# Causal attention on one Trainium2 core: 64-row matmuls in pairs, the attend with the probabilities stationary, sums from a column of ones

## The chip, the core and the metric

One NeuronCore of a Trainium2 chip. The metric is the device time of one execution in microseconds, the median of the runs shown. The engines are TensorE (PE; its weight loads are listed as PEld), VectorE (DVE), ScalarE (ACT), GpSimd (POOL) and SyncE (SP), which issues the DMAs.

## What is computed

A model of five layers runs over x of shape (128, 8192), which becomes h of shape (128 samples, 128 tokens, 64): a convolutional tokeniser with self-attention, attention with L1 distances, routed layers, a causal attention, and a mixture of eight experts. Each of the last four adds its result to h, from a layer norm of h. The causal attention is

```python
def _L1_attn_ref(x, Wq, bq, Wk, bk, Wv, bv, Wu, bu):
    b, t, e = x.shape
    h = Wq.shape[1] // e
    q = (x @ Wq + bq).reshape(b, t, h, e)
    k = (x @ Wk + bk).reshape(b, t, h, e)
    v = (x @ Wv + bv).reshape(b, t, h, e)
    scores = jnp.einsum('bihe,bjhe->bhij', q, k) / jnp.sqrt(jnp.asarray(e, jnp.float32))
    i = jnp.arange(t)[:, None]
    j = jnp.arange(t)[None, :]
    scores = jnp.where(j >= i, -jnp.inf, scores)
    scores = jnp.where(i == 0, 0.0, scores)
    att = jax.nn.softmax(scores, axis=-1)
    att = jnp.where(i == 0, 0.0, att)
    out = jnp.einsum('bhij,bjhe->bihe', att, v).reshape(b, t, h * e)
    return out @ Wu + bu
h = h + _L1_attn_ref(_layernorm(h, axis=-1), ...)
```

with b = 128, t = 128, e = 64 and 8 heads, in float32. A token attends to earlier ones only, and token 0 to none.

## The kernel before

`h` stays in SBUF with the tokens on the 128 partitions, and the layers run one after another over all 128 samples: `tokenise` (lines up to 410), `l1_attention` (to 930), `routed_layers` (to 1151), `causal_attention` (L1178 to L1420) and `experts`. The weights of the causal layer are loaded by DMAs during the layer ahead of it; in the stage itself no DMA is issued. Each stage ends with a block that clears its semaphores.

The causal stage takes samples t = 4n + b, in groups n of four (`CG`), b = 0 to 3. Each engine has a program of its own, with a function `step(n, slot, b)` that is called once per sample and that issues parts of several samples in a fixed order written by hand; semaphores join the engines. Two heads share one block of 128 partitions (a head pair, `HPAIRS` = 4).

- Two samples' normalised inputs stand on the two halves of the partitions. To keep them apart, `xpad` holds each with zeros in the other half (L1258, L1259), so that the projections of queries (L1376), keys (L1379) and values (L1410) are matmuls on all 128 rows with 512 moving columns. One head pair of queries and keys of a whole group is made per step, six samples ahead.
- `kpad` holds the keys of a head pair, again with zeros in the other half (VectorE L1280, ScalarE L1331), so that the scores of two heads are one matmul of 256 columns (L1355), two samples ahead.
- VectorE scales and masks the scores (L1268) and takes the negated maximum of each row (L1273). ScalarE makes eight exponentials of 128 x 128 (L1315), each with a sum along the row by the accumulator, which a second record reads out. That is one sample ahead of the transposes.
- VectorE inverts the sums (L1247), puts zero for token 0 (L1250) and multiplies the probabilities (L1252, `pr`). TensorE transposes eight heads (L1364), ScalarE copies them to `prT` (L1320).
- The attend (L1402) has the values of a head as the stationary operand (64 columns, so two heads go to the two halves of the output's partitions) and the transposed probabilities moving, and gives the output with the head's channels on the partitions. ScalarE copies it to `outT` (L1308).
- Once per group the output projection (L1388) makes four samples at once, with the channels on the partitions; ScalarE adds the bias (L1336), TensorE transposes back (L1394), VectorE adds two parts to h (L1287, L1289).
- The layer norm of group n+3 is VectorE's in steps b = 2 and 3 (helpers at L80 to L94) with a power on GpSimd (L99).

All eight PSUM banks are in use: 0 and 1 for projections, 2 and 3 for scores, 4 and 5 for transposed probabilities, 6 for the attend, 7 for inputs and outputs. TensorE's order in a step, in three of its lines:

```python
if there(t + 2):        # scores of t+2
    ...
if there(t):            # transposes of t, which wait for the normalisation
    pe.wait_ge(s.norm, t + 1)
```

and then queries and keys, the group's output projection (b = 0) or transposes (b = 1), the attend of t, the values of t+4 and the input of group n+3.

## Time and profile before

| what | us |
| --- | --- |
| median of 3 runs | 6238.59 (6235.87 to 6238.65) |
| the profiled execution | 6238.5, its span 6236.7 |
| TensorE matmuls busy in the span | 5962.5 (96%) |
| VectorE busy | 5405.5 (87%) |
| ScalarE busy | 5121.9 (82%) |
| GpSimd busy | 223.7 (4%) |
| granted TensorE clock, mean | 0.987 |
| causal stage, first memset to last addition | 4968.92 to 5926.34 |

Times in the trace are microseconds from the start of the span. A float32 matmul is two records of TensorE, with a weight load each; a transpose is one. The end of a matmul record is modelled, and records overlap, so the distance between two starts says what a matmul costs in a stream. "Idle before" in brackets is the time that the engine stood still ahead of a row, with what ended it. The granted clock is 1.00 at 2.4 GHz and 0.50 at 1.2 GHz.

### The profile page before, as it was taken

To read this page: it belongs to the slowest core of one execution; us is meant where nothing else is said; L and a number is where in the kernel's file an instruction comes from. 1 tells how busy PE (TensorE), PEld (TensorE's weight loads), DVE (VectorE), ACT (ScalarE), POOL (GpSimd) and SP (SyncE) were. 2 spreads that over 40 slices of the span, in tenths; PEclk is the share of its full clock that TensorE was granted. 3 is DMA by queue.
4 is the path that set the end of the run, shared out by engine and by line. 5 is a ranking of instruction groups with operands and counts; after the bars stand their busy time and mean duration, and the time that the engine had idled before them with its cause. 6 is when DMAs were issued, how large, how long until landed. Compare 5 with 4: busy or idle time off the path is not lost. (4 is left out here: it accounts for less than half of the span.)

```text
span 6236.7 us, 128812 instructions
## 1 busy us (share of the span) xinstructions
PE 5962.5 (96%) x48340; PEld 2576.8 (41%) x48360; DVE 5405.5 (87%) x9422; ACT 5121.9 (82%) x7455; POOL 223.7 (4%) x212
## 2 busy tenths in 40 slices
PE   8979999999999999999999999999998799999989
PEld 4543333333333333333333333333333566666633
DVE  5549999999999999999999999999997588888776
ACT  2229999999999999999999999999996488888844
POOL 0000000000000000000000000000000300000010
PEclk9989999999999999999999999999999999999989
DMA  5311111111111111111111111111111000000000
GB/s 107 68 23 32 32 32 32 34 34 32 32 32 34 34 32 32 33 34 32 32 32 33 34 32 32 32 34 34 32 32 52 0 1 0 0 0 0 1 11 17
DMA packets 194152, 180.99 MB, mean 29 GB/s; under 512 B 43458, under 2 KB 176802, under 8 KB 184226
## 3 DMA queue, kind: packets, MB, share of 16 engines
q1 hardware_dynamic: 193570, 172.92, 11.0%
q8 instruction: 403, 6.60, 0.4%
q14 instruction: 179, 1.47, 0.1%
HBM read 88.93 MB, written 71.30 MB: 26 GB/s over the span
## 5 line engine op out<-in xcount | busy, mean ns | idle before, releaser
L832 ACT ACTIVATE l_tiles<-l_qs,l_nxh 128x1024 f32<-128x1024 f32 x3584 | 3783.1, 1138 | 298.3 <-PE banks L862 270.0
L862 PE MATMUL banks<-l_tiles,l_window 128*32 128x512 f32 x32768 | 3604.2, 594 | 64.9 <-ACT l_tiles L832 40.0
L776 DVE TENSOR_SCALAR l_tiles<-l_qs,l_xT 128x1024 f32<-128x1024 f32 x4608 | 3188.9, 745 | 173.4 <-PE banks L862 170.4
L862 PEld LDWEIGHTS banks<-l_tiles,l_window 128*32 128x32 f32 x32768 | 1019.1, 110 | 2454.2 <-issue 2217.8
L1315 ACT ACTIVATE ca_pr<-ca_sc,ca_nmax 128x128 f32<-128x128 f32 x1024 | 396.0, 389 | 2.4
L1355 PE MATMUL banks<-ca_kpad,ca_q 128*128 128x256 f32 x1024 | 242.2, 379 | 0.6 <-issue 0.6
L99 POOL TENSOR_TENSOR l_ln_rstd<-l_ln_var,l_ln_minus_half 128x2 f32<-128x2 f32 x64 | 81.1, 1267 | 4166.0 <-DVE l_ln_var L733 4166.0
L683 DVE SCALAR_TENSOR_TENSOR banks<-banks,l_xterm,l_terms 128x128 f32<-128x128 f32 x768 | 222.1, 349 | 4.4 <-PE banks L862 4.4
L1355 PEld LDWEIGHTS banks<-ca_kpad,ca_q 128*128 128x128 f32 x1024 | 192.1, 190 | 67.3 <-issue 47.5
L701 DVE TENSOR_TENSOR l_a<-l_a,l_den 128x512 f32<-128x512 f32 x256 | 175.1, 684 | 44.0 <-issue 44.0
L1268 DVE SCALAR_TENSOR_TENSOR ca_sc<-banks,caw_mask 128x1024 f32<-128x1024 f32 x128 | 156.1, 1219 | 51.8 <-PE banks L1355 51.8
L874 PEld LDWEIGHTS banks<-l1w_ident,l_a 128*128 128x128 f32 x1024 | 107.5, 141 | 216.5 <-issue 213.8
L1315 ACT ACTIVATION_READ_ACCUMULATOR ca_pr<-ca_sc,ca_nmax 128x1 f32 x1024 | 191.8, 187 | 0.0
L261 DVE TENSOR_REDUCE tok_h1raw<-banks 128x64 f32<-128x512 f32 x128 | 86.9, 689 | 112.9 <-PE banks L359 108.5
L797 ACT ACTIVATE l_a<-banks 128x512 f32<-128x512 f32 x256 | 149.0, 582 | 42.8 <-DVE banks L683 42.8
L1331 ACT ACTIVATE ca_kpad<-banks,caw_bqk 64x512 f32<-64x512 f32 x128 | 87.3, 682 | 109.0 <-DVE ca_kpad L1280 109.0
L690 DVE TENSOR_REDUCE l_den<-l_a 128x4 f32<-128x516 f32 x256 | 174.7, 682 | 0.7 <-ACT l_a L797 0.7
L874 PE MATMUL banks<-l1w_ident,l_a 128*128 128x128 f32 x1024 | 167.9, 286 | 1.9 <-DVE l_a L701 1.9
L1252 DVE TENSOR_TENSOR ca_pr<-ca_pr,ca_tot 128x1024 f32<-128x1024 f32 x128 | 156.8, 1225 | 4.4
L1273 DVE TENSOR_REDUCE ca_nmax<-ca_sc 128x8 f32<-128x1024 f32 x128 | 156.1, 1220 | 4.4
L674 DVE TENSOR_TENSOR l_v<-banks,l1w_bv 128x1024 f32<-128x1024 f32 x128 | 154.0, 1203 | 0.0
L1364 PE MATMUL banks<-caw_ident,ca_pr 128*128 128x128 f32 x1024 | 136.2, 277 | 17.5 <-DVE ca_pr L1252 17.5
(262 smaller groups left out, 5594.0 us busy)
## 6 DMA issues: line engine op xcount, KB each, us to landing
l_bounce<-l_a SPq DMA_DIRECT2D x1024, 64.0 KB, 2.0
l_eT<-l_bounce SPq DMA_DIRECT2D x256, 256.0 KB, 3.1
tok_taps<-tok_h SPq DMA_DIRECT2D x192, 64.0 KB, 2.0
tok_xin<-in_x_rows_dram SPq DMA_DIRECT2D x32, 255.9 KB, 7.2
tok_xin<-in_x_rows_dram SPq DMA_DIRECT2D x16, 256.0 KB, 6.2
out_dram<-h SPq DMA_DIRECT2D x16, 256.0 KB, 2.6
rtw_wr<-in_rt_wr_dram SPq DMA_DIRECT2D x1, 2064.0 KB
exw_select_f<-in_ex_select_dram SPq DMA_DIRECT2D x1, 1024.0 KB, 7.5
```

The costliest lines, as they stand in the source:

```text
L683: nc.vector.scalar_tensor_tensor(out=logits, in0=logits, scalar=xterm[:, bank, c:c + 1], in1=terms[:, c // 2], op0=ALU.subtract, op1=ALU.add)\
L690: nc.vector.tensor_reduce(den[:, slot, :], a[:, slot, :, 0:T + 1], AX.X, ALU.add).then_inc(s.total, 1)
L701: nc.vector.tensor_tensor(e, e, spread(den[:, slot, :], 2, T), ALU.mult).then_inc(s.norm, 1)
L776: nc.vector.tensor_scalar(tiles[:, m, c, :], qs[:, j, :], xT[:, j, key:key + 1], 0.0, ALU.subtract, ALU.max).then_inc(s.tile_vector, 1)
L832: nc.scalar.activation(tiles[:, m, c, :], qs[:, j, :], ACT.Abs, scale=0.5, bias=nxh[:, j, key:key + 1]).then_inc(s.tile_scalar, 1)
L862: mm = nc.tensor.matmul(PS[32 * c:32 * c + 32, bank % 2, :], window[:, hh, BANK_QUADS - 1 - kq:BANK_QUADS - 1 - kq + 32], tiles[:, m, :, h ...
L874: mm = nc.tensor.transpose(PS[:, 2, c * T:(c + 1) * T], a[:, slot, c, 0:T], ident[:])
L1252: nc.vector.tensor_tensor(pr[:, b % 2], pr[:, b % 2], spread(tot[:, b % 2], 2, TOK), ALU.mult)\
L1268: nc.vector.scalar_tensor_tensor(out=sc[:, b % 2], in0=PS[:, 2:4, :].rearrange("p a (h t) -> p (a h) t", t=TOK), scalar=D ** -0.5, in1=spr ...
L1273: nc.vector.tensor_reduce(nmax[:, b % 2], sc[:, b % 2], AX.X, ALU.max, negate=True)\
L1315: last = nc.scalar.activation(pr[:, e, c, :], sc[:, e, c, :], ACT.Exp, bias=nmax[:, e, c:c + 1], accum_out=tot[:, e, c:c + 1])
L1355: mm = nc.tensor.matmul(PS[:, 2 + hp // 2, (hp % 2) * 2 * TOK:(hp % 2 + 1) * 2 * TOK], q[:, kslot, hp, kb, :], kpad[:, kslot, hp, kb].rear ...
```

## The change

`causal_attention` is written anew, and one constant is added; the other layers and the layouts of the inputs stay.

- `xpad` and `kpad` go. A sample's input stands on 64 rows of `xT`, a head's queries and keys on 64 rows of `q` and `k`. Queries, keys, values and scores are matmuls on 64 rows, issued in turn for the upper and the lower rows, with outputs in two PSUM banks.
- The queries are scaled as they are copied, so the masking is an addition. The maximum stays.
- The exponentials have no accumulator. `v` has 65 columns per head, the last always 1.0, set by one memset at the start.
- The attend has a head's transposed probabilities as the stationary operand (128 columns) and its 65 columns of values moving. Tokens are on the partitions of the result, and its column 64 is the row's sum. VectorE inverts the sums and divides the result (`o`), which is then transposed (four transposes), copied (`oT`) and projected (four matmuls of 64 columns), once per sample. The update of h is one addition; the output bias is made a row by a matmul at the start and added to h per group.
- The eight exponentials of a sample are split in two halves around the copy of the preceding sample's output. The normalisation works a group nearer to its use.

The core of the diff; lines taken away are those of the function above:

```diff
+        xT = p.sb("xT", [P, 2, CG // 2, TOK])
+        q = p.sb("q", [P, 2, HPAIRS, 2, CG // 2, TOK])
+        k = p.sb("k", [P, 2, HPAIRS, 2, CG // 2, TOK])
+        v = p.sb("v", [P, 2, CG, HEADS, D + 1])
...
+        QK_AHEAD = CG + 1
...
+        def qk_at(n, slot, b):
+
+            return (n + 1, 1 - slot, b + 1) if b < CG - 1 else (n + 2, slot, 0)
...
+                nc.gpsimd.memset(v[:], 1.0).then_inc(s.ones_set, 1)
...
+                def normalise(t, n, b):
+                    dve.wait_ge(s.o_psum, t)
+                    dve.wait_ge(s.norm, count(t - 1))
+                    sums = PS[:, 6:8, :].rearrange("p a (c w) -> p (a c) w", w=TOK)
+                    nc.vector.reciprocal(rinv[:], sums[:, :, D]).then_inc(s.rinv, 1)
+                    dve.wait_ge(s.rinv, t)
+                    dve.wait_ge(s.oT_psum, count(t - 1))
+                    nc.vector.scalar_tensor_tensor(
+                        out=o[:], in0=sums[:, :, 0:D], scalar=later[:, 0:1], in1=spread(rinv[:], 2, D), op0=ALU.mult, op1=ALU.mult).then_inc(s.norm, 1)
 
                 def step(n, slot, b):
                     t = CG * n + b
+                    if there(t - 1):
+                        normalise(t, n, b)
+                    if there(t + 1):
+                        e = (b + 1) % 2
+                        dve.wait_ge(s.scores, t + 2)
+                        dve.wait_ge(s.exp, count(t))
+                        nc.vector.tensor_tensor(sc[:, e], PS[:, 2:4, :].rearrange("p a (h t) -> p (a h) t", t=TOK),
+                                                spread(mask[:], 1, HEADS), ALU.add).then_inc(s.masked, 1)
+                        dve.wait_ge(s.masked, t + 2)
+                        nc.vector.tensor_reduce(nmax[:, e], sc[:, e], AX.X, ALU.max, negate=True).then_inc(s.nmax, 1)
+                    if there(t - 1):
+                        dve.wait_ge(s.u_psum, t)
+                        dve.wait_ge(s.biased, n if b == 0 else n + 1)
+                        ht = h[:, bass.ds(t - 1, 1), :].rearrange("p o d -> p (o d)")
+                        nc.vector.tensor_tensor(ht, ht, PS[:, 7, 0:D], ALU.add).then_inc(s.added, 1)
+                    if there(CG * (n + 1)) and b % 2 == 1:
+                        m = b // 2
+                        dve.wait_ge(s.v_psum, 2 * (n + 1) + m + 1)
+                        dve.wait_ge(s.o_psum, count(CG * n))
+                        nc.vector.tensor_tensor(
+                            v[:, 1 - slot, 2 * m:2 * m + 2, :, 0:D], PS[:, 0:2, :].rearrange("p a (h w) -> p a h w", w=D),
+                            spread(bv[:].rearrange("p (h w) -> p h w", w=D), 1, 2), ALU.add).then_inc(s.v, 1)
+                    if there(CG * (n + 2)):
...
+                            nc.vector.tensor_tensor(hf, hf, spread(bu_row[:], 1, CG), ALU.add).then_inc(s.biased, 1)
+                            dve.wait_ge(s.x_psum, f)
+                            layer_norm_end(dve, nc, f, ln, s)
+                        if b == 2:
+                            dve.wait_ge(s.x_psum, f + 1)
+                            dve.wait_ge(s.v_psum, count(2 * (f - 1)))
+                            nc.vector.tensor_copy(xT[:, slot].rearrange("p a t -> p (a t)"), PS[:, 0, 0:CG // 2 * TOK])\
+                                .then_inc(s.xT, 1)
...
+                def exponentials(t, b, heads):
+                    e = b % 2
+                    for c in heads:
+                        last = nc.scalar.activation(pr[:, e, c, :], sc[:, e, c, :], ACT.Exp, bias=nmax[:, e, c:c + 1])
+                    last.then_inc(s.exp, 1) if heads[-1] == HEADS - 1 else None
 
                 def step(n, slot, b):
                     t = CG * n + b
                     if there(t - 1):
+                        act.wait_ge(s.prT_psum, t)
+                        act.wait_ge(s.o_psum, count(t - 1))
                         nc.scalar.activation(prT[:], PS[:, 4:6, :].rearrange("p a (h t) -> p (a h) t", t=TOK),
                                              ACT.Copy).then_inc(s.prT, 1)
+                    if there(t + QK_AHEAD):
+                        group, kslot, hp = qk_at(n, slot, b)
+                        act.wait_ge(s.qk_psum, t + QK_AHEAD + 1)
+                        act.wait_ge(s.scores, count(CG * (group - 1)))
+                        made = PS[:, 0:2, :].rearrange("p b (w m t) -> p w b m t", w=2, t=TOK)
+                        nc.scalar.activation(q[:, kslot, hp], made[:, 0], ACT.Identity, bias=bqk[:, 0, hp:hp + 1],
+                                             scale=D ** -0.5).then_inc(s.q, 1)
+                        nc.scalar.activation(k[:, kslot, hp], made[:, 1], ACT.Identity, bias=bqk[:, 1, hp:hp + 1])\
+                            .then_inc(s.k, 1)
+                    if there(t):
+                        act.wait_ge(s.nmax, t + 1)
+                        act.wait_ge(s.prT_psum, count(t - 1))
+                        exponentials(t, b, range(0, HEADS // 2))
+                    if there(t - 1):
+                        act.wait_ge(s.oT_psum, t)
+                        act.wait_ge(s.u_psum, count(t - 1))
+                        nc.scalar.activation(oT[:].rearrange("p a t -> p (a t)"), PS[:, 6, :], ACT.Copy).then_inc(s.oT, 1)
+                    if there(t):
+                        exponentials(t, b, range(HEADS // 2, HEADS))
...
+                    if there(t - 1):
+                        pe.wait_ge(s.exp, t)
+                        pe.wait_ge(s.prT, count(t - 1))
+                        for c in range(HEADS):
+                            mm = nc.tensor.transpose(PS[:, 4 + c // 4, (c % 4) * TOK:(c % 4 + 1) * TOK],
+                                                     pr[:, (b + 1) % 2, c, :], ident[:])
+                        mm.then_inc(s.prT_psum, 1)
+                    if there(t + QK_AHEAD):
+                        group, kslot, hp = qk_at(n, slot, b)
+                        pe.wait_ge(s.xT, count(group + 1))
+                        pe.wait_ge(s.k, count(t + QK_AHEAD))
+                        pe.wait_ge(s.v, count(2 * n + (2, 2, 3, 3)[b]))
+                        for which in range(2):
+                            for a in range(2):
+                                rows = slice(64 * a, 64 * a + 64)
+                                mm = nc.tensor.matmul(PS[:, a, 256 * which:256 * (which + 1)],
+                                                      wqk[rows, which, hp * P:(hp + 1) * P],
+                                                      xT[rows, kslot].rearrange("p m t -> p (m t)"), start=True, stop=True)
+                        mm.then_inc(s.qk_psum, 1)
+                    if there(t - 1):
+                        vslot, vb = (slot, b - 1) if b else (1 - slot, CG - 1)
+                        pe.wait_ge(s.prT, t)
+                        pe.wait_ge(s.v, 2 * n + (0, 1, 1, 2)[b])
+                        pe.wait_ge(s.added, count(t - 1))
+                        pe.wait_ge(s.oT, count(t - 1))
+                        for c in range(HEADS):
+                            mm = nc.tensor.matmul(PS[:, 6 + c // 4, (c % 4) * TOK:(c % 4) * TOK + D + 1],
+                                                  prT[:, HEAD_ORDER.index(c), :], v[:, vslot, vb, c, :],
+                                                  start=True, stop=True)
+                        mm.then_inc(s.o_psum, 1)
+                    if there(t + 1):
+                        kslot, kb = (slot, b + 1) if b < CG - 1 else (1 - slot, 0)
+                        pe.wait_ge(s.k, CG * (n + 1) if b < CG - 1 else CG * (n + 2))
+                        pe.wait_ge(s.masked, t + 1)
                         for hp in range(HPAIRS):
+                            for a in range(2):
+                                rows = slice(64 * a, 64 * a + 64)
+                                mm = nc.tensor.matmul(PS[:, 2 + a, hp * TOK:(hp + 1) * TOK],
+                                                      q[rows, kslot, hp, kb % 2, kb // 2, :],
+                                                      k[rows, kslot, hp, kb % 2, kb // 2, :], start=True, stop=True)
                         mm.then_inc(s.scores, 1)
+                    if there(t - 1):
+                        pe.wait_ge(s.norm, t)
                         for hp in range(HPAIRS):
+                            mm = nc.tensor.transpose(PS[:, 6, hp * TOK:(hp + 1) * TOK],
+                                                     o[:, 2 * hp:2 * hp + 2, :].rearrange("p a w -> p (a w)"), ident[:])
+                        mm.then_inc(s.oT_psum, 1)
+                    if there(CG * (n + 1)) and b % 2 == 1:
+                        m = b // 2
+                        pe.wait_ge(s.xT, n + 2)
+                        pe.wait_ge(s.k, t + QK_AHEAD + 1 if there(t + QK_AHEAD) else SAMPLES)
+                        for a in range(2):
+                            rows = slice(64 * a, 64 * a + 64)
+                            mm = nc.tensor.matmul(PS[:, a, :], xT[rows, 1 - slot, m, :], wv[rows, :], start=True, stop=True)
+                        mm.then_inc(s.v_psum, 1)
+                    if there(CG * (n + 2)) and b == 2:
+                        pe.wait_ge(s.ln_done, n + 3)
+                        pe.wait_ge(s.k, count(t + QK_AHEAD + 1))
                         for m in range(CG // 2):
+                            mm = nc.tensor.transpose(PS[:, 0, m * P:(m + 1) * P],
                                                      ln.xn[:, 2 * m:2 * m + 2, :].rearrange("p b w -> p (b w)"), ident[:])
                         mm.then_inc(s.x_psum, 1)
+                    if there(t - 1):
+                        pe.wait_ge(s.oT, t)
+                        for hp in range(HPAIRS):
+                            mm = nc.tensor.matmul(PS[:, 7, 0:D], oT[:, hp, :], wu[:, hp, :], start=(hp == 0),
+                                                  stop=(hp == HPAIRS - 1))
+                        mm.then_inc(s.u_psum, 1)
```

## Rows read from the trace of the kernel before

**Rows 1.** Busy us by stretch (PE, PEld, DVE, ACT, POOL), then PEclk, DMA, GB/s

```profile
5030.00:5890.00 860.00, 842.44 (x4971) 544.30 (x4970) 743.62 (x1129) 735.52 (x2426) 29.19 (x29) 1.00 0.00 0
```

**Rows 2.** Who waited for whom, 5030 to 5890: total us, times, longest

```profile
ACT ca_kpad L1331 <- DVE ca_kpad L1280: 99.6, 119, 1.0
```

**Rows 3.** Order in time, TensorE, one sample: start, us, instruction

```profile
5525.37 1.89 PE L1355 MATMUL banks<-ca_kpad,ca_q 128*128 128x256 f32 x8
5527.10 1.04 PE L1364 MATMUL banks<-caw_ident,ca_pr 128*128 128x128 f32 x8
5527.97 1.02 PE L1376 MATMUL banks<-ca_xpad,caw_wqk 128*128 128x512 f32 x2
5528.83 1.02 PE L1379 MATMUL banks<-ca_xpad,caw_wqk 128*128 128x512 f32 x2
...
5531.55 1.04 PE L1402 MATMUL banks<-ca_prT,ca_v 128*64 128x128 f32 x16
5532.52 1.12 PE L1410 MATMUL banks<-caw_wv,ca_xpad 128*128 128x512 f32 x2
```

**Rows 4.** Order in time, TensorE: the first and the last transposes of probabilities

```profile
5011.10 1.04 PE L1364 MATMUL banks<-caw_ident,ca_pr 128*128 128x128 f32 x8
...
5914.09 1.97 PE L1364 MATMUL banks<-caw_ident,ca_pr 128*128 128x128 f32 x8
```

**Rows 5.** Order in time, ScalarE: copy of an output, then exponentials

```profile
5524.81 0.60 ACT L1308 ACTIVATE ca_outT<-banks 128x512 f32<-128x512 f32 x1
5525.44 0.40 ACT L1315 ACTIVATE ca_pr<-ca_sc,ca_nmax 128x128 f32<-128x128 f32 x1
5525.74 0.19 ACT L1315 ACTIVATION_READ_ACCUMULATOR ca_pr<-ca_sc,ca_nmax 128x1 f32 x1
5525.84 0.39 ACT L1315 ACTIVATE ca_pr<-ca_sc,ca_nmax 128x128 f32<-128x128 f32 x1
```

**Rows 6.** Order in time, TensorE and its loads, earlier attention's values on 64 rows

```profile
3026.69 1.99 PE L903 MATMUL banks<-l1w_wv,l_xT 64*128 64x512 f32 x8
3028.61 0.49 PE L894 MATMUL banks<-l_xT,l_qsum 128*128 128x128 f32 x2
...
3026.69 0.30 PEld L903 LDWEIGHTS banks<-l1w_wv,l_xT 64*128 64x128 f32 x4 [0.17 <-issue]
```

**Rows 7.** Order in time, TensorE, routed layers: their output

```profile
4873.26 1.89 PE L1144 MATMUL banks<-rtw_wo,rt_hid 128*128 128x64 f32 x16
```

**Rows 8.** Order in time, a handoff chain of the causal stage

```profile
5518.81 1.01 POOL L99 TENSOR_TENSOR ca_ln_rstd<-ca_ln_var,ca_ln_minus_half 128x4 f32<-128x4 f32 x1 [27.75 <-DVE ca_ln_var L89]
5519.14 1.23 DVE L1252 TENSOR_TENSOR ca_pr<-ca_pr,ca_tot 128x1024 f32<-128x1024 f32 x1
...
5520.42 1.09 PE L1364 MATMUL banks<-caw_ident,ca_pr 128*128 128x128 f32 x8 [0.56 <-DVE ca_pr L1252]
...
5521.55 1.02 ACT L1320 ACTIVATE ca_prT<-banks 128x1024 f32<-128x1024 f32 x1
```

**Rows 9.** Groups of VectorE by shape, and one line (durations min/median/max)

```profile
L1264 DVE TENSOR_TENSOR ca_v<-banks,caw_bv 128x512 f32<-128x512 f32 x128 | 88.0, 687 | 46.7 <-PE banks L1410 45.6
...
L1247 DVE RECIPROCAL ca_tot<-ca_tot 128x8 f32<-128x8 f32 x128 | 24.4, 190 | 2.7 <-ACT ca_pr L1315 2.7
...
L294 DVE SCALAR_TENSOR_TENSOR tok_h<-banks,tok_gamma,tok_h 128x512 f32<-128x512 f32 x16 | 12.0, 751 | 8.7 <-PE banks L399 8.7
...
L94 DVE TENSOR_TENSOR rt_ln_xn<-rt_ln_xc,rt_ln_rstd x16: 783/790/858, 4816.0 to 4949.4; 128x512 f32<-128x512 f32 x16
```

**Rows 10.** Order in time, the stage's start (a memset) and its last addition

```profile
4969.85 6.93 POOL L1232 MEMSET ca_kpad<- 128x8192 f32 x1
...
5925.92 0.42 DVE L1289 TENSOR_TENSOR h<-h,banks 128x256 f32<-128x256 f32 x1
```

**Rows 11.** Order in time, TensorE near the stage's end, and busy time by stretch

```profile
5906.41 1.09 PE L1402 MATMUL banks<-ca_prT,ca_v 128*64 128x128 f32 x16 [1.44 <-ACT ca_prT L1320]
...
5908.00:5925.00 17.00, 12.19 (x59) 7.75 (x60) 2.25 (x4) 7.03 (x22) 0.00 (x0) 0.50 0.01 1
```

197 lines of the change are left out of this document (35 added, 162 removed).

## The prediction, made before the change was run

> **What bounds the kernel now.** I read the busy time by stretch first. In the steady part of the causal stage TensorE is busy 842 of 860 us at full clock, VectorE 744, ScalarE 736 [rows 1]. Nothing outside this stage is touched, and the next stage starts when its last addition is done. The waits come second: the longest outside GpSimd is ScalarE's, 100 us for VectorE's half of the keys [rows 2]. The other two engines have such room to wait and TensorE has not, so TensorE is the bound. Third, its order within a sample [rows 3]: scores start at 5525.37 and the transposes at 5527.10 (1.73), those take 0.87 to the next start, the projection of the queries 0.86 (the keys' as much), the attend 0.97. Fourth, the pace: the first group of eight transposes starts at 5011.10, the last at 5914.09 [rows 4]; 903.0 us over 127 samples are 7.11 us each. By [rows 1] that is 6.97 of TensorE, 6.15 of VectorE, 6.08 of ScalarE.
>
> **The change on TensorE.** Prices are start to start, at full clock.
> - Scores: four matmuls of 256 columns become eight of 128 on 64 rows, in pairs. Do such pairs overlap? The value projection of the earlier attention shows it: four 64-row matmuls of 512 columns, eight records, last 1.92 us to the next group's start, though one such matmul on all rows, two records, already takes 0.86 (5527.97 to 5528.83, [rows 3]) and four would take 3.4. Its first four weight loads fit in 0.30 us, so loads overlap too [rows 6]. Two groups of rows thus halve the time: scores 0.86 for 1.73.
> - Queries and keys: 0.86 for 1.72. Values: one pair of 512 columns per two samples, 0.43 for 0.86.
> - Going from 64-row to full matmuls costs something: 1.92 against 4 x 0.43 = 1.72 is 0.2 us, of which I put 0.1 before and 0.1 behind the group; 0.3 is the upper end, with a first load of 0.107 that nothing hides. There are 2.5 such groups per sample.
> - Attend: the probabilities become the stationary operand, 128 columns wide, and 65 columns of values move. The nearest row is the routed output, eight matmuls of 64 moving columns, 16 records in 1.89 us [rows 7]; eight transposes take 0.87 to the next start, 0.109 each, and end at 1.04, so one record lasts 0.28 [rows 3]; the output's records then start every (1.89 - 0.28)/15 = 0.107 us, as often as the transposes', though they move half the columns. So the weight load sets the pace and moving few columns saves nothing. Eight matmuls: 1.71 for 0.97.
> - Output: four transposes (0.43) and four matmuls of 64 columns, eight records (0.86), per sample, for one projection and four transposes per group of four.
>
> Sum: transposes 0.86, queries and keys 0.86, attend 1.71, scores 0.86, transposes of the output 0.43, values 0.43, normalised input 0.05, projection 0.86 = 6.06, and 2.5 x 0.2 to 0.3 for the changes of mode: 6.6 to 6.8 against 6.97. So TensorE wins little: what the pairs give, the attend and the per-sample output take back.
>
> The Trainium skill has a rule against this attend (TensorEngine Tiling (Array Packing), When to Use Tiling): where the moving operand has at most 64 columns, swap operands and tile columns, which is the form of the kernel before. This trace agrees: the form before makes the same product in 1.04 us [rows 3], the routed output's form needs 1.89. With it the chain below would be some 0.9 shorter, 7.05, and the time near 6220.
>
> **On the other two.** VectorE loses the 1.23 us normalisation of the probabilities [rows 8], the half of the keys and half of the output additions. It gets a reciprocal of eight numbers, 0.19, and the division of 512 sums read from PSUM: 0.69 by the value addition, 0.75 by a scalar_tensor_tensor of that size on PSUM; I take 0.75 [rows 9]. With mask and maximum at 1.22 each and the values at 1.22 per two samples, as 1024 elements take [rows 8], and norm and additions near 1.0, it has 5.0 per sample. ScalarE drops eight accumulator reads: an exponential starts 0.40 us after the last one, its read 0.30 after it [rows 5], so without the read I take 0.30 (ends: 0.29, and 0.39, the whole record). Its copies stay, so it has 6.08 less 8 x 0.10, near 5.2 without the output's bias too. By totals every engine gains, and the stage would be shorter.
>
> **The path that sets the end.** The new order closes a ring within one sample. TensorE transposes the probabilities of t-1 only when ScalarE has finished their exponentials; ScalarE then copies, TensorE attends, VectorE divides, TensorE transposes the output, ScalarE copies it, and only behind that copy in ScalarE's order stand the last four exponentials of t, for which the next transposes wait. Before, the exponentials stood a sample ahead of the transposes, with the normalisation between, and such a ring had two samples to close in. In time from the start of the transposes:
> - 8 transposes that waited: 1.09; handoff 0.05 (VectorE ends at 5520.37, TensorE starts at 5520.42) [rows 8]: 1.14
> - copy to SBUF 1.00 (1.02 in the row) and handoff: 2.19
> - attend, 1.89 and 0.1 for a first load that nothing hides: 4.18
> - handoff, reciprocal 0.19, handoff 0.04, division 0.75: 5.21
> - handoff; 4 transposes, 3 x 0.107 + 0.28 = 0.60, and 0.05 for having waited: 5.91
> - handoff; copy of the output, 0.60 [rows 5]: 6.56
> - four exponentials, 3 x 0.30 + 0.39, starting 0.09 before the copy's record ends, as an exponential does behind an accumulator read [rows 5]: 7.76; handoff: about 7.8.
>
> Beside the ring, all hidden: queries and keys (TensorE, 1.1 to 2.0), their two copies and the first four exponentials (ScalarE, 2.1 to 4.6, then idle until 5.96), scores (4.2 to 5.06, just clear of 5.26, no room for 0.86 more), mask and maximum (VectorE, 5.3 to 7.7), values, and the output projection (6.61 to 7.7). The update of h waits for that projection and stands on VectorE ahead of the addition of the values, which comes on odd samples: 7.75 + 0.2 + 1.2 = 9.2, that is 1.4 into the next sample. But the next projection of queries and keys needs the banks that this addition reads. So on even samples it starts at 1.44, not 1.1, ends at 2.4, and attends 0.3 later. The whole chain shifts with it. Mean: 7.8 + 0.15 = 7.95. The layer norm's last part on VectorE (with GpSimd's power of 1.01 within, [rows 8]) ends some 3.7 into a sample, ahead of the division at 4.2: hidden, at 0.5 from not being so.
>
> **Ends.** The memsets shrink: 8192 zeros took 6.93 us [rows 10], so 4160 ones take 3.5, and those of the padded inputs go too (1024 elements, 0.87 at that rate): -4.3. The ramp to the first transposes had 34 us from the end of the memset. It loses a round of queries and keys and the normalisation, five rounds of 2.7 and the rest come to about 28.5: -5.5. Behind the last transposes before: 5926.34 - 5914.09 = 12.25 [rows 4, 10]; new, at low clock, 11.7: -0.5. Bias row and scaled bias run beside the memset: 0. No transfer is added.
>
> **Sum.** 127 x (7.95 - 7.11) = +106.7, less 10.3: **+96 us**. The profiled execution took 6238.5 (span 6236.7), 0.1 from the median of the runs. Prediction: 6335 us.
>
> Bounds of this case: with division 0.69, attend 1.89, no 0.05 for having waited, exponentials 0.29 apart and no delay on even samples the ring is 7.5, which gives 6278. With division 0.86 (the longest 512-element operation with a broadcast operand, median 0.79 [rows 9]) and 0.1 for each of nine handoffs it is 8.5, which gives 6405. Its own range, ends not all at once: 6285 to 6395.
>
> **Rivals.**
> - *The ring is not what binds; TensorE is.* Then a sample is TensorE's own 6.8 us: 127 x -0.31 - 10 = -50, 6189 us; **faster**. For it: all engines' totals fall, and scores and projections do overlap the waits. Against it: no operation of the ring can start before the one ahead of it. It decides where the ring falls below 7.19 us (7.11 and 10.3/127); I get 7.8, and the exponentials behind the copy are 1.2 of that. Chance 0.07.
> - *The two meet*, ring and TensorE both near 7.2: 6238. 0.04.
> - *Pairs of 128 columns don't overlap*, as the pair shown has 512 columns per load and a load is about as long as these matmuls (0.107). Scores take 1.72, end at 5.9, and the output's transposes wait for them, not for the division: 0.85 x 127 = +108, 6443 us. The four loads in 0.30 us speak against it. 0.10.
> - *The clock falls.* In the last samples of before TensorE stood idle for 1.44 us ahead of an attend, in a stretch with little else for it, and from 5908 on the granted clock was 0.50 (1.2 GHz, half of the 2.4) [rows 11], and eight transposes took 1.97 [rows 4]. Then TensorE's parts of the ring grow by 0.9 + 1.6 + 0.5 = 3.0, some 380 us over the whole stage: 6715. Against it: the new sample leaves TensorE no gap over 0.9 us. Chance 0.05.
>
> **How the numbers follow.** The forecast has 0.74, the rivals 0.07, 0.04, 0.10, 0.05. The range starts a little below the forecast's lower bound, at 6275, and reaches up to the third rival, 6445; left out are 0.16 and the tails. A measurement of this kernel can tell about 0.2% (12 us) from nothing. Slower: 0.74 + 0.10 + 0.05 = 0.89, faster 0.07, same 0.04.
>
> **What would show it.** Right: first to last transposes of probabilities near 1010 us; before them TensorE idle about 0.3 us for an exponential; ScalarE idle over 1 us per sample for the output's transposes; queries and keys late on even samples behind the value addition; granted clock 1.00. The attend's 16 records at 0.107 apart, eight pair records of the scores in about 1.0 us. Wrong: TensorE without waits and a sample below 7.2 us; scores over 1.5 us; exponentials still 0.39 apart; clock below 1.

## The result, and the profile after

The kernel after the change takes **6377.4 us** (median of 4 runs, 6377.1 to 6379.0), before it 6238.5 on the same chip: the ratio is 1.022, 95% interval 1.021 to 1.024. It is slower, by 139 us. The forecast was 6335 (6275 to 6445). Its profiled execution has a span of 6375.6 us.

Busy time by stretch (columns as in [rows 1]) and the waits, both in the steady part of the causal stage of the kernel after:

```profile
5030.00:6040.00 1010.00, 911.42 (x7641) 727.33 (x7640) 598.94 (x908) 635.04 (x1469) 32.20 (x29) 1.00 0.00 0
```

```profile
DVE ca_rinv L1255 <- PE banks L1388: 299.5, 113, 3.7
ACT ca_oT L1347 <- PE banks L1406: 151.4, 113, 1.5
ACT ca_prT L1329 <- PE banks L1366: 140.2, 114, 1.3
PEld banks L1427 <- ACT ca_oT L1347: 88.9, 113, 0.9
PEld banks L1377 <- DVE ca_v L1282: 54.3, 56, 1.1
```

Against [rows 1] TensorE went from 98% busy to 90%, VectorE from 86 to 59, ScalarE from 86 to 63, and yet the stage is longer. Per sample, VectorE and ScalarE have less to do than before (4.9 and 5.2 us for 6.2 and 6.1). TensorE has not: 90% of the 8.23 us that a sample now takes in this stretch is 7.43, and 98% of the 7.19 before was 7.04. Against [rows 2], where one wait of 100 us stood out, each engine now waits for the next one on a cycle: VectorE's reciprocal for TensorE's attend (L1388), ScalarE's copy of the output for its transposes (L1406), the copy of the transposed probabilities for L1366, the projection for ScalarE. That is how a chain of handoffs looks in the waits: all engines have time, and each of these handoffs is waited for about once a sample.

The order in time of two samples that follow each other, VectorE's norm and all loads but those of the scores left out:

```profile
5540.30 0.97 PEld L1399 LDWEIGHTS banks<-ca_k,ca_q 64*128 64x128 f32 x16
5540.30 1.16 PE L1399 MATMUL banks<-ca_k,ca_q 64*128 64x128 f32 x16
5540.41 0.21 DVE L1255 RECIPROCAL ca_rinv<-banks 128x8 f32<-128x8 f32 x1 [2.81 <-PE banks L1388]
5540.65 0.75 DVE L1258 SCALAR_TENSOR_TENSOR ca_o<-banks,caw_later,ca_rinv 128x512 f32<-128x512 f32 x1
...
5541.46 0.66 PE L1406 MATMUL banks<-caw_ident,ca_o 128*128 128x128 f32 x4
...
5542.05 1.13 PE L1415 MATMUL banks<-caw_wv,ca_xT 64*128 64x512 f32 x4
5542.15 0.60 ACT L1347 ACTIVATE ca_oT<-banks 128x512 f32<-128x512 f32 x1 [1.51 <-PE banks L1406]
5542.65 1.26 ACT L1321 ACTIVATE ca_pr<-ca_sc,ca_nmax 128x128 f32<-128x128 f32 x4
...
5543.10 1.10 PE L1427 MATMUL banks<-caw_wu,ca_oT 128*128 128x64 f32 x8
...
5544.05 1.04 PE L1366 MATMUL banks<-caw_ident,ca_pr 128*128 128x128 f32 x8
5544.44 0.22 DVE L1277 TENSOR_TENSOR h<-h,banks 128x64 f32 x1 [0.45 <-PE banks L1427]
5544.64 1.22 DVE L1282 TENSOR_TENSOR ca_v<-banks,caw_bv 128x1024 f32<-128x1024 f32 x1
5545.13 1.02 ACT L1329 ACTIVATE ca_prT<-banks 128x1024 f32<-128x1024 f32 x1 [1.22 <-PE banks L1366]
...
5545.91 1.14 PE L1377 MATMUL banks<-ca_xT,caw_wqk 64*128 64x256 f32 x8 [0.82 <-DVE ca_v L1282]
...
5546.98 2.00 PE L1388 MATMUL banks<-ca_v,ca_prT 128*128 128x65 f32 x16
...
5552.57 1.09 PE L1366 MATMUL banks<-caw_ident,ca_pr 128*128 128x128 f32 x8
5552.66 0.22 DVE L1277 TENSOR_TENSOR h<-h,banks 128x64 f32 x1
...
5553.60 1.14 PE L1377 MATMUL banks<-ca_xT,caw_wqk 64*128 64x256 f32 x8
```

The ring can be followed by eye: attend, 5540.41, 5540.65, 5541.46, 5542.15, 5542.65, and next transposes. On a sample with value matmuls (L1415) the last link is another one. The exponentials end at 5543.91, but TensorE has started its output projection at 5543.10, behind the value matmuls, and reaches the transposes at 5544.05. The sample from 5544.05 to 5552.57 takes 8.52: its projection of queries and keys starts only at 5545.91, 1.86 into it, behind the value addition L1282. The one from 5552.57 starts it at 1.03 and takes 7.88. So it goes on: 7.88 or 8.03, and 8.44 to 8.53 on every second sample.

The first and the last group of transposes, the start of the stage and its last addition, as in [rows 4, 10]:

```profile
4967.80 0.10 POOL L1236 MEMSET ca_ln_minus_half<- 128x4 f32 x1 [17.75 <-SPq L1233]
4967.83 3.56 POOL L1237 MEMSET ca_v<- 128x4160 f32 x1
...
5008.50 1.97 PE L1366 MATMUL banks<-caw_ident,ca_pr 128*128 128x128 f32 x8 [1.98 <-ACT ca_pr L1321]
...
6054.43 1.91 PE L1366 MATMUL banks<-caw_ident,ca_pr 128*128 128x128 f32 x8
...
6066.03 0.22 DVE L1277 TENSOR_TENSOR h<-h,banks 128x64 f32<-128x64 f32 x1 [3.87 <-PE banks L1427]
```

That is 1045.9/127 = 8.24 us per sample for 7.11: +142.9. From the first memset to the first transposes it takes 40.7 us, before 42.2 (from 4968.92); from the last transposes to the end 11.8 for 12.3. The stage begins 1.1 us earlier, and 1 us more is won behind it: 142.9 - 1.5 - 0.4 - 1.1 - 1.0 = 139.

### The profile page after: what moved, and what is told of

Same layout as the page of the kernel before. It is cut to its first block and busy times, and to the rows that moved or that the text cites. A ratio compares the mean times of both kernels' runs of the same rounds, so it can differ in the third digit from the quotient of the medians.

```text
span 6375.6 us, 133609 instructions
## 1 busy us (share of the span) xinstructions
PE 6019.1 (94%) x51030; PEld 2762.6 (43%) x51050; DVE 5239.2 (82%) x9168; ACT 5001.0 (78%) x6399; POOL 222.7 (3%) x211
## 3 DMA queue, kind: packets, MB, share of 16 engines
q14 instruction: 176, 1.44, 0.1%
## 5 line engine op out<-in xcount | busy, mean ns | idle before, releaser
L1321 ACT ACTIVATE ca_pr<-ca_sc,ca_nmax 128x128 f32<-128x128 f32 x1024 | 324.1, 392 | 0.0
L1255 DVE RECIPROCAL ca_rinv<-banks 128x8 f32<-128x8 f32 x128 | 26.5, 207 | 351.0 <-PE banks L1388 351.0
L1388 PE MATMUL banks<-ca_v,ca_prT 128*128 128x65 f32 x2048 | 256.8, 279 | 14.8 <-ACT ca_prT L1329 13.2
L1388 PEld LDWEIGHTS banks<-ca_v,ca_prT 128*128 128x128 f32 x2048 | 239.9, 193 | 60.5 <-issue 37.8
L1329 ACT ACTIVATE ca_prT<-banks 128x1024 f32<-128x1024 f32 x128 | 131.0, 1023 | 159.2 <-PE banks L1366 159.2
L1347 ACT ACTIVATE ca_oT<-banks 128x512 f32<-128x512 f32 x128 | 76.4, 597 | 184.0 <-PE banks L1406 184.0
L1377 PE MATMUL banks<-ca_xT,caw_wqk 64*128 64x256 f32 x1024 | 151.8, 416 | 52.6 <-DVE ca_v L1282 48.7
L1427 PE MATMUL banks<-caw_wu,ca_oT 128*128 128x64 f32 x1024 | 143.2, 283 | 38.8 <-ACT ca_oT L1347 38.8
L1269 DVE TENSOR_TENSOR ca_sc<-banks,caw_mask 128x1024 f32<-128x1024 f32 x128 | 156.8, 1225 | 19.6 <-PE banks L1399 8.7
L1427 PEld LDWEIGHTS banks<-caw_wu,ca_oT 128*128 128x128 f32 x1024 | 125.5, 193 | 102.0 <-ACT ca_oT L1347 102.0
```

The lines of the kernel that those rows point to most:

```text
L1269: nc.vector.tensor_tensor(sc[:, e], PS[:, 2:4, :].rearrange("p a (h t) -> p (a h) t", t=TOK), spread(mask[:], 1, HEADS), ALU.add).then_inc ...
L1321: last = nc.scalar.activation(pr[:, e, c, :], sc[:, e, c, :], ACT.Exp, bias=nmax[:, e, c:c + 1])
L1377: mm = nc.tensor.matmul(PS[:, a, 256 * which:256 * (which + 1)], wqk[rows, which, hp * P:(hp + 1) * P], xT[rows, kslot].rearrange("p m t - ...
L1388: mm = nc.tensor.matmul(PS[:, 6 + c // 4, (c % 4) * TOK:(c % 4) * TOK + D + 1], prT[:, HEAD_ORDER.index(c), :], v[:, vslot, vb, c, :], sta ...
L1427: mm = nc.tensor.matmul(PS[:, 7, 0:D], oT[:, hp, :], wu[:, hp, :], start=(hp == 0), stop=(hp == HPAIRS - 1))
```

## Experiments

Ratios are against the kernel before in the same session. "A sample" is the mean over 100 samples of the steady part (8.23 in the kernel after, 7.19 in the one before). The intervals of e1, e4 and e11 lie largely over that of the kernel after, so these medians do not tell the kernels apart, and the samples in the traces decide.

| run | us | ratio, 95% interval | a sample | clock of the span |
|---|---|---|---|---|
| after | 6377.4 | 1.022 [1.021, 1.024] | 8.23 | 0.985 |
| e1 no reciprocal | 6372.5 | 1.021 [1.019, 1.023] | 8.14 | 0.984 |
| e2 half of the scores | 6437.2 | 1.031 [1.030, 1.033] | 8.52 | 0.973 |
| e3 values first | 6346.1 | 1.017 [1.015, 1.018] | 7.92 | 0.985 |
| e4 exponentials first | 6368.0 | 1.020 [1.019, 1.022] | 8.09 | 0.984 |
| e5 pairs alone | 6117.4 | 0.980 [0.978, 0.982] | 6.22 | 0.985 |
| e6 projection later | 6396.5 | 1.025 [1.023, 1.027] | 8.49 | 0.972 |
| e7 attend 33 columns | 6422.9 | 1.029 [1.027, 1.031] | 8.46 | 0.977 |
| e8 update ahead of norm | 6283.3 | 1.006 [1.005, 1.008] | 7.49 | 0.985 |
| e9 values stationary | 6266.2 | 1.004 [1.003, 1.005] | 7.33 | 0.987 |
| e10 both | 6219.0 | 0.996 [0.995, 0.998] | 7.03 | 0.986 |
| e11 scores twice | 6387.0 | 1.024 [1.022, 1.025] | 8.23 | 0.985 |

**Is it the ring? One link shorter.** It leaves out the reciprocal: all sums are taken as 1.

```diff
+                nc.vector.memset(rinv[:], 1.0).then_inc(s.rinv, 1)
...
-                    nc.vector.reciprocal(rinv[:], sums[:, :, D]).then_inc(s.rinv, 1)
```

> The kernel after, without the reciprocal of the sums (0.21 us and a handoff of 0.03 on VectorE); the attend's result is multiplied by 1 instead of divided. Ring theory: the reciprocal lies on the ring of every sample, so 0.25 x 127 = 32 us go, 6345 us. Rival, TensorE sets the pace: no TensorE work goes, so 0, 6377 us.

A sample is 0.09 shorter, where the link and its handoff had 0.24. The median is 5 us lower, which is within the noise; neither theory gave this. The order of TensorE and VectorE in this run says why:

```profile
5541.10 1.16 PE L1399 MATMUL banks<-ca_k,ca_q 64*128 64x128 f32 x16
5542.19 0.66 PE L1406 MATMUL banks<-caw_ident,ca_o 128*128 128x128 f32 x4
```

```profile
5541.20 0.75 DVE L1258 SCALAR_TENSOR_TENSOR ca_o<-banks,caw_later,ca_rinv 128x512 f32<-128x512 f32 x1 [2.80 <-PE banks L1388]
```

The division ends at 5541.95, but the transposes of the output wait behind the scores until 5542.19. Scores take 1.09 to the next start, reciprocal and division with their handoffs 1.16 (5540.30 to 5541.46 after): two links in parallel, 0.07 apart, so to shorten one of them alone is worth at most about that.

**TensorE's work off the ring.** Heads of two pairs get no scores; they keep old ones.

```diff
-                        for hp in range(HPAIRS):
+                        for hp in range(0, HPAIRS, 2):
```

> The kernel after, with half of the score matmuls left out (four of eight heads per sample; their scores are what the bank held). Rival, TensorE sets the pace: 8 of 16 records at 0.107 in pairs are 0.43 us per sample, so -55 us, 6322 us. Ring theory: the scores run beside the reciprocal and the division, so about 0 (-5 to 0), 6372 to 6377 us.

It became slower, 6437, which neither theory had. Three samples of four are as they were (7.88, 8.52, 8.44), so the work itself was free, as the ring says. The fourth takes 9.25 for 8.03, because the granted clock falls to 0.50 for 3.4 us, once every 34 us. That is about half of the 60 us; another 17 are lost in the last five samples, which run at 0.50 throughout and take 11.35 us and more each (last row, columns as in [rows 1]). TensorE of this run:

```profile
5522.80 0.66 PE L1406 MATMUL banks<-caw_ident,ca_o 128*128 128x128 f32 x4 [0.53 <-DVE ca_o L1258]
5524.14 1.17 PE L1427 MATMUL banks<-caw_wu,ca_oT 128*128 128x64 f32 x8 [0.69 <-ACT ca_oT L1347]
5525.30 1.97 PE L1366 MATMUL banks<-caw_ident,ca_pr 128*128 128x128 f32 x8
...
6056.00:6110.00 54.00, 45.29 (x203) 38.68 (x203) 16.59 (x23) 17.96 (x45) 0.00 (x0) 0.50 0.00 1
```

Eight transposes take 1.97 in place of 1.09. Whether it is the missing work was tried by giving it back: the same two pairs' scores are made twice (the other two stay left out).

```diff
-                        for hp in range(0, HPAIRS, 2):
+                        for hp in (0, 0, 2, 2):
```

> The kernel with half of the scores left out (every fourth sample 9.25 us, granted clock 0.50 for 3.4 us in it, 6437 us in all), and in it the scores of the four heads that are made are made twice, into the same places, so that TensorE has its old amount of work and nobody waits for more. The scores of the other four heads stay left out. Theory one, that the clock fell for the amount of TensorE's work: every fourth sample is 8.03 again, granted clock 1.00, 6377 us. Theory two, that it fell for something else (the data of the stale heads, the place of the gaps): 6437 again.

Every sample has its old length again (8.03, 8.52, 7.88, 8.44), the mean is 8.23, and the clock is 1.00 through the steady part. The profiled execution took 6381.3; the median is 6387, 10 us above the kernel after, which is not clear of noise. So the stale data of the other heads was not the cause. The work given back also fills the place in the sample from which it was taken, so whether its amount or its place keeps the clock up is not separated.

**The hold-up of every second sample.** VectorE adds the values ahead of the update of h.

```diff
                     if there(t - 1):
-                        dve.wait_ge(s.u_psum, t)
...
                             spread(bv[:].rearrange("p (h w) -> p h w", w=D), 1, 2), ALU.add).then_inc(s.v, 1)
+                    if there(t - 1):
+                        dve.wait_ge(s.u_psum, t)
```

> The kernel after, with VectorE's addition of the values (odd samples) ahead of the update of h. Ring theory with a hold-up at the banks of the projections: the addition no longer waits for the output projection, the next queries and keys start some 0.55 us earlier on even samples, which fall from 8.5 to 7.9 us; 64 x 0.6 = -38 us, 6339 us. Rival, the long even samples come from something else (a change of mode on TensorE, the later copies of queries and keys): 0, 6377 us.

It took 6346, near the first expectation (6339). Queries and keys start at 1.13 into that sample, not 1.86, and the samples are 7.79 to 8.03, without the long ones.

```profile
5544.49 1.08 PE L1366 MATMUL banks<-caw_ident,ca_pr 128*128 128x128 f32 x8
5545.48 0.21 DVE L1284 TENSOR_TENSOR h<-h,banks 128x64 f32 x1
5545.62 0.73 PEld L1377 LDWEIGHTS banks<-ca_xT,caw_wqk 64*128 64x128 f32 x8 [0.28 <-DVE ca_v L1277]
```

**The exponentials in the ring.** ScalarE makes all eight ahead of its copy of the output.

```diff
-                        exponentials(t, b, range(0, HEADS // 2))
+                        exponentials(t, b, range(HEADS))
...
-                    if there(t):
-                        exponentials(t, b, range(HEADS // 2, HEADS))
```

> The kernel after, with all eight exponentials ahead of ScalarE's copy of the output. Ring theory: the exponentials leave the ring, but in TensorE's order the next transposes stand behind the output projection, which still waits for that copy; so 0.25 us go on the samples without value matmuls and nothing on the others: 64 x 0.25 = -16 us, 6361 us. Rival, the four exponentials behind the copy cost their whole 1.2 us per sample: about -150 us, 6225 us. Rival, TensorE sets the pace: 0.

It took 6368.0, 9 us less than after, within the noise; the samples show the gain. Those without value matmuls are 0.22 shorter (8.30 for 8.52) and the others 0.05, as the first expectation has it. The transposes no longer wait for exponentials, but the output projection stands ahead of them on TensorE and waits for the same copy:

```profile
5550.31 0.60 ACT L1347 ACTIVATE ca_oT<-banks 128x512 f32<-128x512 f32 x1
...
5550.96 1.10 PE L1425 MATMUL banks<-caw_wu,ca_oT 128*128 128x64 f32 x8 [0.47 <-ACT ca_oT L1347]
5551.90 1.04 PE L1364 MATMUL banks<-caw_ident,ca_pr 128*128 128x128 f32 x8
```

From the copy's start to the next transposes it is 1.59, and 1.81 after (5550.76 to 5552.57, with 1.27 of exponentials in it). The ring closes over another link. So the projection has to leave it too. The next kernel does both: exponentials first, and the output projection of t-2 behind the transposes of t-1, with its update of h ahead of the division. The attend's wait for an update of h, which the kernel after has too, now waits for this one.

```diff
+                    if there(t - 2):
+                        pe.wait_ge(s.oT, t - 1)
+                        for hp in range(HPAIRS):
+                            mm = nc.tensor.matmul(PS[:, 7, 0:D], oT[:, hp, :], wu[:, hp, :], start=(hp == 0),
+                                                  stop=(hp == HPAIRS - 1))
+                        mm.then_inc(s.u_psum, 1)
```

> The kernel after with the ring opened: all exponentials ahead of the copy of the output, and the output projection one sample later, behind the next transposes; the update of h a sample later too. No work is left out. Ring theory: the transposes of t no longer wait for the output of t-1, TensorE's own 6.8 us (or ScalarE's chain near 7) sets the pace, 7.1 for 8.24: 127 x -1.14 = -145 us, 6232 us, no faster than the kernel before. Rival, TensorE's own work sets the pace of the kernel after: 6377 us stays. Rival, the ring shrinks only by the exponentials seen on it (0.3 us): 6340 us.

It was slower than the kernel after, 6396, and its trace shows two things that cost the time, a wait and a low clock. The attend waits for the update of h (the attend writes the bank that the update reads), and the update stands on VectorE behind the norm's last part and GpSimd's root:

```profile
5500.06 2.85 PE L1392 MATMUL banks<-ca_v,ca_prT 128*128 128x65 f32 x16 [1.44 <-DVE h L1267]
5502.84 2.08 PE L1403 MATMUL banks<-ca_k,ca_q 64*128 64x128 f32 x16
```

Behind that idle time of 1.44 us the clock is 0.50 for 6.8 us, and the sample takes 10.7 to 11.4 us. None of the three expectations came: the samples without norm or values do take 6.89, but the update's place was in none of them. The next kernel moves the update, behind the value addition and ahead of the norm.

```diff
-                    if there(t - 2):
-                        dve.wait_ge(s.u_psum, t - 1)
...
+                    if there(t - 1):
+                        dve.wait_ge(s.u_psum, t)
```

> The kernel with the projection one sample later, and in it VectorE's update of h moved from behind the last part of the norm to ahead of it (and behind the value addition). In the one stretch of that kernel at full clock, four samples took 6.89, 8.04, 8.41 and 8.00 us; in two of them the attend waited 1.44 and 0.34 us for that update. Theory one, that these waits are what is left beside the value matmuls, and that the clock fell behind the 1.44 us: the four become about 6.9, 7.7, 7.0 and 8.0, mean 7.4, at full clock all through; 127 x (7.4 - 8.24) = -106, 6270 us. Theory two, that the waits are the cause of the length but not of the clock: the clock still falls once in every four samples and takes back some 3 us each time: 6270 + 95 = 6365. Theory three, that another wait stands behind the one removed: 6396 as it was.

It took 6283.3, the clock is 1.00 through the steady part, and the samples are 6.90, 7.66, 6.93, 8.45: theory one, with 7.49 for the expected 7.4. This kernel computes all that the one after the change does, by the same operations, 94 us faster (0.985). With the wait gone the clock stays up, so in this order it was the wait that let it fall. The steady stretch has TensorE busy 96% of the time:

```profile
5030.00:5800.00 770.00, 741.21 (x6434) 611.37 (x6432) 502.17 (x770) 536.03 (x1235) 27.78 (x25) 1.00 0.00 0
```

96% of 7.49 is 7.21 us per sample, more than the 7.04 of the kernel before. So with the ring open TensorE's own work is what is left, and the kernel is still 0.6% slower than the one before.

**The attend's price.** First, half of its columns are left out: the first 32 values of each head are not made, the other 32 and the sum are.

```diff
-                            mm = nc.tensor.matmul(PS[:, 6 + c // 4, (c % 4) * TOK:(c % 4) * TOK + D + 1],
-                                                  prT[:, HEAD_ORDER.index(c), :], v[:, vslot, vb, c, :],
+                            mm = nc.tensor.matmul(PS[:, 6 + c // 4, (c % 4) * TOK + 32:(c % 4) * TOK + D + 1],
+                                                  prT[:, HEAD_ORDER.index(c), :], v[:, vslot, vb, c, 32:D + 1],
```

> The kernel after, the attend with 33 of its 65 moving columns (half of each head's values is left out, the sum stays). If the loads of 128 columns set its pace, as the 0.107 us from record to record say: 0, 6377 us. If the moving columns set it: 16 x 0.027 = 0.43 us per sample on the ring, -55 us, 6322 us. A third way: less TensorE activity lets the clock fall, as it did with half of the scores, and the time rises.

The group takes what it took with 65 columns:

```profile
5513.12 2.00 PE L1388 MATMUL banks<-ca_v,ca_prT 128*128 128x33 f32 x16
```

Samples at full clock are 7.85, 8.50, 8.01, 8.41, mean 8.19: the first expectation, for the pace. But here too the clock falls in places, 0.96 in the mean of 5060 to 5990, and the time is 6423, which is the third expectation. In the first 290 us of the steady part it did not fall:

```profile
5030.00:5320.00 290.00, 263.34 (x2219) 210.65 (x2216) 174.01 (x265) 184.02 (x425) 8.89 (x8) 1.00 0.00 0
```

Then the attend in the form of the kernel before. The sum is left out, and the reciprocal is of ones.

```diff
-                            mm = nc.tensor.matmul(PS[:, 6 + c // 4, (c % 4) * TOK:(c % 4) * TOK + D + 1],
-                                                  prT[:, HEAD_ORDER.index(c), :], v[:, vslot, vb, c, :],
+                            mm = nc.tensor.matmul(PS[64 * (c % 2):64 * (c % 2) + 64, 6, (c // 2) * TOK:(c // 2 + 1) * TOK],
+                                                  v[:, vslot, vb, c, 0:D], prT[:, HEAD_ORDER.index(c), :],
...
-                    nc.vector.reciprocal(rinv[:], sums[:, :, D]).then_inc(s.rinv, 1)
+                    nc.vector.reciprocal(rinv[:], v[:, 0, 0, :, D]).then_inc(s.rinv, 1)
```

> The kernel after with the attend in the form of the kernel before: the values (64 columns) are loaded on alternating halves of the columns and the probabilities (128 columns) move. The sum by the column of ones is left out, the reciprocal is taken of eight ones, and the product stands transposed where the division reads it, so that only the time is of interest. All that follows keeps its size. Ring theory: the attend takes 0.97 where it took 1.90, each sample gets 0.93 shorter, 127 x 0.93 = 118, 6259 us. Rule of the skill (few moving columns: swap the operands): the same number, the form alone is worth 118. Rival one, another chain takes over: scores, norm and both copies of ScalarE end as before, so that at most 0.4 per sample is won: 6326. Rival two, the clock: with 0.93 us less work per sample TensorE's granted clock falls in every fourth sample or so, as with half of the scores left out, which gives back 60 to 100 us: 6320 to 6360.

```profile
5505.06 1.09 PE L1387 MATMUL banks<-ca_prT,ca_v 128*64 128x128 f32 x16
5506.09 1.16 PE L1398 MATMUL banks<-ca_k,ca_q 64*128 64x128 f32 x16
```

1.03 to the next start for 1.93; a sample is 0.90 shorter, and the time 6266, 111 us less. The ring theory gave 6259. The Trainium skill's rule that the prediction weighed (TensorEngine Tiling (Array Packing), When to Use Tiling) is to swap the operands where the moving one has at most 64 columns. The trace agrees: 1.03 for 1.93.

**Both at once**, the edits of the last two kernels that gained:

> Both at once: the projection one sample later with the update of h ahead of the norm (7.49 us per sample, 6283 us), and the attend with the values loaded and the probabilities moving (0.93 less per sample by itself). As there, the sum by the column of ones is left out and the reciprocal is of eight ones. Theory one, the gains add, since in the first each sample is TensorE's own order of work or the ring, and the attend stands in both: 7.49 - 0.93 = 6.56, 127 x (6.56 - 8.24) = -213, 6164 us. Theory two, another engine's chain takes over: ScalarE has 4.9 us and VectorE 4.6 us of work per sample, so it would be the copies of queries and keys and the exponentials behind them, or the norm's last part ahead of the division; then at most half of the 0.93 is won and the time is near 6224. Theory three, the clock falls, as TensorE has the least work of all kernels here: 6220 or more, with the granted clock below 1.

6219.0, theory two (6224). It is under the kernel before by 0.4%, though with the sum left out. A sample is 7.03, not 6.56: the exponentials are again what the transposes wait for, now by way of ScalarE's copies of queries and keys. One link after the other, 5512.01 to 5518.81 (6.80):

```profile
5512.01 1.09 PE L1363 MATMUL banks<-caw_ident,ca_pr 128*128 128x128 f32 x8
...
5512.94 1.00 PE L1369 MATMUL banks<-caw_wu,ca_oT 128*128 128x64 f32 x8
...
5513.99 1.14 PE L1380 MATMUL banks<-ca_xT,caw_wqk 64*128 64x256 f32 x8
...
5515.17 0.69 ACT L1335 ACTIVATE ca_q<-banks,caw_bqk 128x512 f32<-128x512 f32 x1 [0.93 <-PE banks L1380]
5515.75 0.68 ACT L1337 ACTIVATE ca_k<-banks,caw_bqk 128x512 f32<-128x512 f32 x1
...
5516.32 2.44 ACT L1320 ACTIVATE ca_pr<-ca_sc,ca_nmax 128x128 f32<-128x128 f32 x8
...
5518.81 1.09 PE L1363 MATMUL banks<-caw_ident,ca_pr 128*128 128x128 f32 x8 [0.83 <-ACT ca_pr L1320]
```

**The pairs without the rest.** The kernel before, with its two-sample pipeline, its attend and its normalisation; only queries, keys, scores and values become 64-row matmuls without padding, and ScalarE copies all of the keys.

```diff
-                            mm = nc.tensor.matmul(PS[:, 2 + hp // 2, (hp % 2) * 2 * TOK:(hp % 2 + 1) * 2 * TOK],
-                                                  q[:, kslot, hp, kb, :], kpad[:, kslot, hp, kb].rearrange("p a t -> p (a t)"),
+                            for a in range(2):
+                                rows = slice(64 * a, 64 * a + 64)
+                                mm = nc.tensor.matmul(PS[:, 2 + a, hp * TOK:(hp + 1) * TOK],
+                                                      q[rows, kslot, hp, kb % 2, kb // 2, :],
+                                                      k[rows, kslot, hp, kb % 2, kb // 2, :], start=True, stop=True)
```

> The kernel before with one part of the change: inputs, queries and keys on 64 rows without zeros, scores, queries and keys as 64-row matmuls in pairs, values as single 64-row matmuls; ScalarE copies all of the keys. Normalisation, attend and output as before. If the pairs gain and the new attend, its per-sample output and the ring lose: TensorE needs 6.97 - 1.72 + 0.5 = 5.7 us per sample, VectorE 5.3, ScalarE 6.1 sets the pace, 127 x -0.9 and 8 us of memsets: 6117 us. Rival, the 64-row matmuls are what makes the change slow (changes of mode, loads): 6238 us or more.

```profile
5060.00:5600.00 540.00, 511.84 (x4652) 357.02 (x4648) 471.75 (x716) 517.92 (x1762) 22.15 (x22) 1.00 0.00 0
```

6117.4 for 6117 expected, faster than both kernels: 2.0% under the one before, 260 us under the one after. A sample is 6.22 and ScalarE is busy 96% of it, TensorE 95%. What was slow is not the pairs but the rest of the change: the attend's form, its output once per sample, and the ring that the order closes. This run takes them back together and does not say how much each cost; for the attend's form alone there is e9's 111 us.

## Why the prediction was right, and where it was off

*Direction and mechanism.* The sample got longer, as forecast, because a ring within one sample took the place of a bound by TensorE. Values stationary (e9) shortens one link of the ring by 0.90 and the sample by 0.90; e2, e7 and e11 change work beside it or columns that cost nothing, and the samples at full clock stay within 0.04; e8 takes two links out and gets 0.74.

*TensorE's total: forecast to fall, and it rose.* "6.6 to 6.8 against 6.97", the text says, and "by totals every engine gains". VectorE and ScalarE gain; TensorE is busy 7.43 us per sample for 7.04, and in e8, where it hardly waits, 7.21. The sum has the attend at 1.71 where the ring, and the trace, have 1.9; the scores take 1.09 to the next start, the output's transposes 0.59 for 0.43 (5541.46 to 5542.05), the projection 0.95 for 0.86. The ring hid this in the kernel after. It is why e8 does not get below the kernel before, and the rival "TensorE binds" would not have given 6189 either.

*The links.* The undisturbed sample takes 7.88 or 8.03, mean 7.96, for 7.8 forecast, which is 20 us in all: the attend 2.00 for 1.89 and 0.1 (its records start 0.112 apart, not 0.107), reciprocal 0.21 for 0.19, division 0.75, transposes of the output 0.66, exponentials 1.27 for four. Scores 1.09 for 0.86 and the changes of mode. The prediction closes the ring with an exponential on every sample. On the samples with value matmuls it is the output projection behind them that the transposes follow, which the prediction had as hidden; e4, which takes the exponentials out, wins only 0.05 there.

*The scores "4.2 to 5.06, just clear of 5.26".* With 1.09 they end at 5.38 into the sample that starts at 5536.01, and the output's transposes start at 5.45: still clear, by 0.07, but a second chain beside VectorE's. With the two so close the reciprocal by itself is worth 0.09, not 0.24 (e1), a step that the sum had no term for.

*The hold-up of every second sample: mechanism right, size off.* "Attends 0.3 later", the text says, and has queries and keys at 1.44. They start at 1.86, and the sample is 0.4 to 0.65 longer than its neighbours, 0.55 in the mean for the 0.3 forecast. Part of what I left out of the chain is TensorE's order: the value matmuls (L1415, 1.05 to the next start) stand ahead of the output projection. That starts at 5543.10, 0.35 after the copy L1347 ended at 5542.75, so the update of h and the value addition behind it are later by as much. The mean of a sample is 8.24 for 7.95: +36 of the 42 us by which the forecast was short, 16 of them from the hold-up (0.27 for 0.15) and 20 from the links. e3 removes the hold-up: 0.31 per sample, 31 us.

*The ends: -10.3 forecast, -1.9 measured* (-1.5 ahead of the first transposes, -0.4 behind the last). The memset took 3.56, as said, but the time it left was not won: the granted clock was 0.54 from 4968 to 5012, in the kernel before 0.80 from 4970 to 5011. The first eight transposes take 1.97 where they take 1.09 at full clock. What in the new ramp kept the clock low was not tried. Another 2 us were won outside (stage start and what follows).

```profile
4968.00:5012.00 44.00, 24.01 (x110) 15.80 (x109) 17.72 (x27) 10.95 (x22) 5.62 (x3) 0.54 0.00 1
```

*Rivals.* TensorE binds (6189) and both meet (6238) did not come: the ring is 7.9, above the 7.19 at which it decides. Pairs do overlap at 128 columns: eight matmuls in 1.09, not 1.72. The clock did not fall in the steady part, as forecast, but the argument for it, "no gap over 0.9 us", was too weak: e2 has no gap over 0.82 us in this stretch, and its clock falls there all the same. That this rival did not come was in part luck: half of the scores less, and it does.

*The rule on few moving columns.* "The ring would be some 0.9 shorter, and the time near 6220", 115 under the forecast: e9 measured 111 under the kernel after.

## What to carry to other kernels

Before an order of work is made tighter, write down the cycle of handoffs that it closes, with the time of each link, and compare it with the busiest engine's total; where it is longer, work taken off beside it wins nothing and the kernel gets slower by the difference. Then add up the busiest engine's total start to start, with the same prices as in the chain: here 0.2 of the attend was in the one and not in the other. On an engine with a fixed order, the chain contains what stands ahead of the link as well as the link: the norm ahead of the update cost 113 us in one kernel here, clock included, and the update ahead of the values 31 in another. When a change has parts, try the part that shortens the bound alone (here the pairs, -2.0%) before the parts that reorder.

## What was not expected of the hardware

**Less work for TensorE can cost time by its clock.** Four kernels of one order, with the stretch in us from the start of the span:

| kernel | TensorE busy in the steady part | granted clock there |
|---|---|---|
| after, 5030 to 6040 | 911 of 1010 us (90%) | 1.00 |
| half of the scores, 5060 to 5990 | 805 of 930 (87%), part of it at low clock | 0.95 |
| 33 columns in the attend, 5060 to 5990 | 847 of 930 (91%), part of it at low clock | 0.96 |
| the same, 5030 to 5320 | 263 of 290 (91%) | 1.00 |
| values stationary, 5030 to 5800 | 689 of 770 (89%) | 1.00 |

The busy share does not sort them. Half of the scores left out costs 60 us, though the samples at full clock keep their length, and giving the work back, read by nobody, restores every sample. Why the kernel with the values stationary keeps the clock while the one with 33 columns does not, and why that one kept it for its first 290 us, is open.

**In this attend, half of the moving columns are worth nothing.** 33, 64 [rows 7] or 65 columns against 128 x 128 stationary: 16 records in 2.00, 1.89 and 2.00 us, in all three 0.112 us apart.

**64-row pairs** of 128 columns run two at a time, loads included: eight in 1.09 us to the next group, with its own 16 loads in 0.97. The Trainium skill says that different tiles can load and multiply in parallel (TensorEngine Tiling (Array Packing), Key Properties), and these rows agree.
